# The first scores, row maxima and shift rows of three attentions, moved into the end units of the stage ahead

## The chip, the cores and the metric

The kernel runs on the 8 cores of one Trainium2 chip. Each core computes two of the 16 batches, with no exchange between cores. The metric is the device time of the slowest core, in microseconds (us). TensorE (PE) multiplies, its weight load is shown apart (PEld), VectorE is DVE, ScalarE is ACT, GpSimd is POOL, SyncE (SP) issues DMAs. Each engine runs its own instructions strictly in order and waits on semaphores.

## What is computed

Two decoder layers on x (16 x 256 x 128), with layer norms after each part. In short:

```
x = layernorm(x + attention_rope(x))            # 16 heads of 8, 256 keys      stage "rope"
x = layernorm(x + attention(x, ctx))            # 16 heads of 64, 1601 keys    stage "wide"
x = layernorm(x + x @ W.T + pooled(x) @ disha)  # feed-forward                 in "wide"
x = layernorm(x + attention_chunked(x))         # 16 heads of 8, 256 keys      stage "chunked"
x = layernorm(x + attention(x, ctx))            # 16 heads of 8, 1601 keys     stage "cross"
x = layernorm(x + mixture_of_8_experts(x))      #                              stage "moe"
```

The softmax subtracts the row maximum of rough (f16) scores. The kernel therefore computes for each group of heads first rough scores and their maxima, then turned scores with the maxima already subtracted, then their exponentials and the weighted sums.

## The kernel before

**Stages and blocks.** Each stage is one block of the program: at its end all five engines meet at a barrier (lines L867 and L1338 are where the blocks of `attention8` and `wide_attention` are opened and closed), and no engine begins the next stage before the last has arrived. Stages are rope, wide, chunked, cross, moe, in this order; `attention8` is run for rope, chunked and cross, `wide_attention` for wide.

**Groups.** In an `attention8` stage a batch has 4 groups of 4 heads, in wide 8 groups of 2 heads. For group G:
- `scores` (PE, L914, L918, L1375): rough scores in chunks, each into a score bank of PSUM: 4 chunks in rope and chunked, 32 in cross (3 banks in turn), 16 in wide (2 banks). They need the group's keys and queries.
- `maxima` (DVE, L1114, L1117, L1580): one TENSOR_REDUCE for each chunk, which frees its bank. After the last chunk three small operations (L1122 to L1128, L1584 to L1590) write minus the maximum into the tile `minus_max` or `wide_MX`.
- `max_rows` (PE, L927, L1383) turns them; `add_max` (DVE, L1137, L1598) puts these shift rows into the queries. In the kernel's lists this pair is ("MT", g).
- `scoresT` (PE, L937; L1396 and L1397 in wide), which needs the shift rows, `exps` (ACT, L1025, L1499), `weigh` (PE, L950, L1409), and, in wide, sums of the exponentials on POOL (L1545, L1548).

Within a stage the maxima run one or two groups ahead of the turned scores. At a stage's start nothing is ahead, so the block opens with all of group 0's chunks, their maxima and the shift rows, and then the first `scoresT`:

```
                for ch in range(CA):
                    scores(0, 0, ch, -1, 0)
                max_rows(-1, 0, ("MT", 7))
```

(wide, PE; DVE has the matching loop of `maxima` and `add_max`, `attention8` has the same two loops.)

**Order of the rest.** All further work is a list of units: `units(...)` for each group, whose units are shared out between the `scoresT` steps, and `post` after the last group. Each engine walks the same list and does its part of each unit. End units of a batch are FG (the last group's output is turned and divided), EO and EW (output projection; DVE then adds and takes the layer norm's statistics), EN (DVE normalizes, after POOL's power in `root`); wide has FT, FW, FN for the feed-forward. A stage also makes operands of the next one "beside" its own: X (x is turned), Q (queries, L366, L406, L621, L697), K and V, T (values). For the queries of cross SP copies each group of `cross_QC` into the tile `queries_apart` by 4 DMAs (`spread_queries`, L579). Units that need a PSUM bank take the shared banks 5 to 7 in turn (`BankPlan`); a unit's matmul waits until the former user of its bank has been read.

**Ends before.** rope: `mixed` of FG, EO, EW, EN with X, Q0, Q1, Q2 of wide. wide: FG, EW, V0, EN, T0, FT, FW, T1, FN, where V and T are the values of chunked. chunked: `mixed` of FG, EO, EW, EN with X, Q0 to Q3 of cross, while SP spreads 16 pieces.

**Starts before.** wide: SP copies the keys' high parts (`copy_high`, L1351, 4 DMAs). chunked: POOL sets half of `queries_apart` to zero (L1081), then `values` of cross (L443, L445); on DVE the unit W of cross (L487 to L492) cuts cross's weights once five loads that ACT's queue issued (L436) have landed. cross: POOL sets the other half of `values`.

Of the kernel before, what the change touches and what calls it, by code (L numbers as in the profile page):

```python
# [52 lines left out]
class Beside:  # L53
# [5 lines left out]
    def __init__(self, phase, units, made, early=0, last=(), before_act=None, before_pool=None, after_sync=None):  # L59
        self.phase, self.units, self.early, self.last, self.made = phase, units, early, list(last), made  # L60
        self.pe, self.act, self.dve, self.pool = made.pe, made.act, made.dve, made.pool
        self.before_act, self.before_pool, self.after_sync = before_act, before_pool, after_sync

# [694 lines left out]
def attention8(k, kind, w, made, beside=None, also=None, prologue_made=False):  # L758
# [16 lines left out]
    cuts = [NK * c // 4 for c in range(5)]  # L775
    CA = HG * QT * 4 if cross else HG
    score_banks = SCORE_BANKS + (SHARED_BANKS[2],) if cross else SCORE_BANKS
    AB = len(score_banks)
    back = [AB if i >= AB else CA - max(j for j in range(CA) if j % AB == i) + i for i in range(CA)]
# [6 lines left out]
    NO_BANK = ("EL", "EN", "A")  # L786
# [5 lines left out]
    def units(b, g, ahead=False):  # L792
# [16 lines left out]
        return mixed(delayed(u) if ahead else u, besides[1 + b * NG + g])  # L809

    def bank_uses(b, us):

        return [(beside.phase, *u[1]) if u[0] == "beside" else (kind, b, u) for u in us
                if u[0] not in NO_BANK and not (u[0] == "beside" and u[1][1][0] in "WZ")]

# [5 lines left out]
    plan.add(bank_uses(-1, prologue + [("MT", 3)]), banks)  # L821
# [8 lines left out]
    with ExitStack() as c:  # L830
# [13 lines left out]
        mfull = sb("mfull", [128, QT, HG])  # L844
        mpart = sb("mpart", [128, QT, HG, 4])
# [11 lines left out]
        s_full, s_free = sem("scores_full"), sem("scores_maxed")  # L857
        t_full, e_done, pv_done = sem("scoresT_full"), sem("exp_done"), sem("pv_done")
        mx_ready, ot_ready = sem("max_ready"), sem("oT_ready")
# [7 lines left out]
        with nc.Block() as block:  # L867
            @block.sync
            def _(sp):
# [21 lines left out]
                if beside and beside.last:  # L891
# [10 lines left out]
            def _(pe):  # L902
                def scores(G, g, par, ch, setup_at):

                    n = G * CA + ch
                    if ch == 0:
                        made.scores_wait(pe, setup_at + 1, g)
                    if due(n + 1 - back[ch]):
                        pe.wait_ge(s_free, n + 1 - back[ch])
                    out = k.ps[:, score_banks[ch % AB]]  # L910
                    if cross:
                        j, t, part = ch // 8, ch // 4 % 2, ch % 4
                        a, z = cuts[part], cuts[part + 1]
                        last = nc.tensor.matmul(out[:, 0:z - a], QZ[:, par, 4 * g + j, t * 128:t * 128 + 128], KO[:, par, g, a:z],  # L914
                                                start=True, stop=True, skip_group_check=True)
                    else:
                        for t in range(QT):
                            last = nc.tensor.matmul(out[:, t * S:t * S + S], QZ[:, par, 4 * g + ch, t * 128:t * 128 + 128],  # L918
                                                    KO[:, par, g, :], start=True, stop=True, skip_group_check=True)
                    last.then_inc(s_full, 1)  # L920

                def max_rows(b, G, u):

                    pe.wait_ge(mx_ready, G + 1)
                    begin(pe, b, u)
                    for t in range(QT):
                        last = nc.tensor.transpose(M(b, u)[:, t * 64:t * 64 + 64].bitcast(F16), MX[:, t, :], ident16[:])  # L927
                    last.then_inc(filled(b, u), 1)

# [48 lines left out]
                def unit(b, par, u, g):  # L978
# [4 lines left out]
                    elif u[0] == "A":  # L983
                        far = g + u[1] >= 4
                        scores(b * 4 + g + u[1], (g + u[1]) % 4, 1 - par if far else par, u[2], b if far else b - 1)
                    elif u[0] == "MT":
                        max_rows(b, b * 4 + g + 1, u)
                    elif u[0] in ("FG", "EO", "EW"):
                        end(b, b - 1, b * 4 + g - 1, u)
                    elif u[0] not in NO_BANK:  # L990
                        made.pe(pe, b, u)
# [27 lines left out]
            def _(act):  # L1019
# [15 lines left out]
                def unit(b, u):  # L1035
# [5 lines left out]
                    elif u[0] not in ("A", "MT", "FG", "EW", "EL", "EN"):  # L1041
# [63 lines left out]
            def _(dve):  # L1105
                def maxima(G, ch):
                    n = G * CA + ch
                    if ch == 0:
                        if due(G):
                            dve.wait_ge(mx_ready, G)  # L1110
                    dve.wait_ge(s_full, n + 1)
                    if cross:
                        j, t, part = ch // 8, ch // 4 % 2, ch % 4
                        nc.vector.tensor_reduce(mpart[:, t, j, part:part + 1], k.ps[:, score_banks[ch % AB], 0:cuts[part + 1] - cuts[part]],  # L1114
                                                AX.X, ALU.max).then_inc(s_free, 1)
                    else:
# [1034 lines left out]
```

## Time and profile before

| | us |
|---|---|
| median of 3 runs | 884.36 (884.13 to 885.68) |
| the profiled execution | 885.08 |
| span of its slowest core (0) | 883.3 |
| spans of the 8 cores | 878.7 to 883.3 |
| busy: PE / DVE / ACT / POOL | 744.2 / 643.2 / 479.8 / 410.3 |

Between the span and the execution's own time lie 1.8 us. The stages stand in the trace of core 0 at: rope 0 to 140, wide 140 to 528, chunked 528 to 611, cross 611 to 822, moe from there. "Opening" means the stretch from a barrier to the first `scoresT` of the new stage: 140.0 to 152.3 in wide, 527.9 to 533.8 in chunked, 610.7 to 629.5 in cross. The granted TensorE clock is a share of 2.4 GHz.

### The profile page before, as it was taken

Reading aid. Unit: us, or ns where it says so; the run is one execution under the profiler, and the core shown is the slowest. Engines: PE = TensorE matmul, PEld = TensorE weight load, DVE = VectorE, ACT = ScalarE, POOL = GpSimd, SP = SyncE. Lnnn points to the kernel's source line nnn. Section 1 sums busy time; section 2 is a strip of 40 time slices with the busy share of each in tenths; the row PEclk is TensorE's granted clock in tenths of the full one; section 3 lists DMA queues with packets and bytes.
Section 4 is the critical chain, followed back from the end, with each engine's and each line's share of the span. In section 5 each row is a group of like instructions: output and inputs, shape, how many; then the busy total and the mean of one; then the engine's idle time right before and its main releaser. Section 6 shows DMA issues by size and latency. Waiting matters only on the chain. (4 is left out here: it accounts for less than half of the span.)

```text
span 883.3 us, 16055 instructions; the slowest of 8 cores (878.7 to 883.3 us)
## 1 busy us (share of the span) xinstructions
PE 744.2 (84%) x5660; PEld 362.0 (41%) x5660; DVE 643.2 (73%) x1349; ACT 479.8 (54%) x902; POOL 410.3 (46%) x353
## 2 busy tenths in 40 slices
PE   2677885888889999999889956895899999999795
PEld 1434331444444555655545643441233333332342
DVE  2666867788888888788786847886887888881334
ACT  1244671345556666566544401690277777677694
POOL 4712340566666666666667724643022226300363
PEclk9989996899999999999999976896699999999798
DMA  6010003000000000000000000100010002100000
GB/s 179 13 40 6 30 1 110 1 20 20 20 20 19 20 20 20 20 20 19 20 20 20 14 10 28 25 2 12 1 34 29 28 28 63 34 1 1 1 1 12
DMA packets 20077, 21.69 MB, mean 25 GB/s; under 512 B 5108, under 2 KB 14070, under 8 KB 19998
## 3 DMA queue, kind: packets, MB, share of 16 engines
q1 hardware_dynamic: 17360, 18.21, 7.7%
q10 hardware_dynamic: 2638, 2.46, 1.0%
q8 instruction: 45, 0.74, 0.3%
q14 instruction: 34, 0.28, 0.1%
HBM read 12.27 MB, written 0.26 MB: 14 GB/s over the span
## 5 line engine op out<-in xcount | busy, mean ns | idle before, releaser
L1548 POOL TENSOR_TENSOR wide_acc<-wide_acc,exps 128x512 f32<-128x512 f32 (+1 forms) x164 | 209.0, 1274 | 88.6 <-ACT exps L1499 75.5
L1025 ACT ACTIVATE exps<-banks 128x512 f32<-128x512 f32 (+1 forms) x272 | 154.7, 603 | 109.8 <-PE banks L937 107.5
L1499 ACT ACTIVATE exps<-banks 128x512 f32<-128x512 f32 (+1 forms) x208 | 122.3, 597 | 117.9 <-PE banks L1397 109.6
L1580 DVE TENSOR_REDUCE wide_mpart<-banks 128x1 f32<-128x400 f32 (+1 forms) x256 | 138.2, 572 | 47.4 <-PE banks L1375 36.2
L1114 DVE TENSOR_REDUCE cross_mpart<-banks 128x1 f32<-128x400 f32 (+1 forms) x256 | 132.2, 568 | 32.1 <-PE banks L914 28.5
L1409 PE MATMUL banks<-exps,values 128*64 128x256 f32 (+1 forms) x832 | 111.9, 393 | 0.0
L1375 PE MATMUL banks<-keys,wide_Q 128*128 128x400 f16 (+1 forms) x256 | 85.1, 356 | 31.2 <-DVE wide_mpart L1580 22.9
L1396 PE MATMUL banks<-wide_Q,keys 128*128 128x256 f16 (+1 forms) x416 | 103.0, 275 | 0.7 <-DVEq L1599 0.7
L1397 PE MATMUL banks<-wide_Q,wide_whole 128*128 128x256 f16 (+1 forms) x416 | 102.8, 275 | 0.0
L914 PE MATMUL banks<-keys,queries_apart 128*128 128x400 f16 (+1 forms) x256 | 84.7, 365 | 13.1 <-PEq L867 9.0
L300 ACT ACTIVATE keys<-banks 64x512 f16<-64x512 f32 (+1 forms) x128 | 64.0, 500 | 46.9 <-PE banks L272 45.7
L937 PE MATMUL banks<-queries_apart,keys 128*128 128x512 f16 (+1 forms) x208 | 80.0, 391 | 5.5 <-DVEq L1139 2.8
L481 POOL TENSOR_TENSOR keys<-cross_raw,cross_hi 128x512 f16<-128x512 f32 (+1 forms) x32 | 30.2, 947 | 115.6 <-ACT cross_hi L474 115.2
L324 DVE TENSOR_TENSOR keys<-banks,keys 64x512 f16<-64x512 f32 (+1 forms) x128 | 73.5, 574 | 13.7 <-ACTq L301 9.8
L950 PE MATMUL banks<-exps,values 128*32 128x256 f32 (+1 forms) x832 | 67.6, 397 | 0.0
L1409 PEld LDWEIGHTS banks<-exps,values 128*64 128x64 f32 (+1 forms) x832 | 51.5, 137 | 36.6 <-issue 18.4
L1375 PEld LDWEIGHTS banks<-keys,wide_Q 128*128 128x128 f16 x256 | 23.6, 98 | 84.8 <-DVE wide_mpart L1580 55.8
L281 PE MATMUL banks<-wide_wv_parts,contextT 128*128 128x512 f16 (+1 forms) x156 | 44.2, 395 | 10.0 <-DVEq L1151 3.3
L914 PEld LDWEIGHTS banks<-keys,queries_apart 128*128 128x128 f16 x256 | 22.9, 99 | 71.0 <-DVE cross_mpart L1114 48.4
L1396 PEld LDWEIGHTS banks<-wide_Q,keys 128*128 128x128 f16 (+1 forms) x416 | 41.5, 100 | 19.2 <-ACT exps L1499 3.5
L1397 PEld LDWEIGHTS banks<-wide_Q,wide_whole 128*128 128x128 f16 (+1 forms) x416 | 41.4, 100 | 16.1 <-issue 0.4
L304 ACT ACTIVATE values<-banks 128x512 f32<-128x512 f32 (+1 forms) x52 | 30.8, 595 | 28.9 <-PE banks L281 28.6
(231 smaller groups left out, 1134.2 us busy)
## 6 DMA issues: line engine op xcount, KB each, us to landing
wide_whole<-keys SPq DMA_DIRECT2D x32, 200.1 KB, 3.1
moe_whole<-in_moe_w SPq DMA_DIRECT2D x16, 256.0 KB, 3.0
wide_whole<-in_ctx ACTq DMA_DIRECT2D x1, 768.0 KB
wide_whole<-in_ctx SPq DMA_DIRECT2D x1, 768.0 KB
wide_whole<-in_wide_wk ACTq DMA_DIRECT2D x1, 512.0 KB, 5.9
wide_whole<-in_wide_wv ACTq DMA_DIRECT2D x1, 512.0 KB, 8.0
queries_apart<-room SPq DMA_DIRECT2D x32, 16.0 KB, 1.8
room<-in_wide_wq SPq DMA_DIRECT2D x1, 512.0 KB, 3.4
```

Source lines behind the costliest of these rows:

```text
L324: nc.vector.tensor_tensor(K1[o, u[1] % 4, i, a:z], M(b, u)[r, 0:z - a], K1[r, u[1] % 4, i, a:z], ALU.subtract)
L914: last = nc.tensor.matmul(out[:, 0:z - a], QZ[:, par, 4 * g + j, t * 128:t * 128 + 128], KO[:, par, g, a:z], start=True, stop=True, skip_g ...
L937: nc.tensor.matmul(psB[0:kn[kt], i], KO[:, par, g, kt * 128:kt * 128 + kn[kt]], QZ[:, par, 4 * g + 2 * i:4 * g + 2 * i + 2, :], start=True ...
L1025: nc.scalar.activation(P[0:kn[kt], (g * STEPS + s) % 8].rearrange("p j q -> p (j q)"), psB[0:kn[kt], s % 2], ACT.Exp, scale=SCALE).then_in ...
L1114: nc.vector.tensor_reduce(mpart[:, t, j, part:part + 1], k.ps[:, score_banks[ch % AB], 0:cuts[part + 1] - cuts[part]], AX.X, ALU.max).then ...
L1375: nc.tensor.matmul(k.ps[:, SCORE_BANKS[ch % AB], 0:z - a], Q1[:, p % 4, i, t * 128:t * 128 + 128], K1[:, p % 4, i, a:z], start=True, stop= ...
L1396: nc.tensor.matmul(out, K1[:, p % 4, i, ks], Q1[:, p % 4, i, :], start=True, stop=False, skip_group_check=True)
L1397: last = nc.tensor.matmul(out, K2[:, p % 2, i, ks], Q2[:, p % 4, i, :], start=False, stop=True, skip_group_check=True)
L1409: last = nc.tensor.matmul(psO[i * DQ:(i + 1) * DQ, 0:S], V[0:kn[t], t, (2 * p + i) * DQ:(2 * p + i + 1) * DQ], P[0:kn[t], (p * KT + t) % 8 ...
L1499: nc.scalar.activation(P[0:kn[t], (p * KT + t) % 8].rearrange("k i q -> k (i q)"), psB[0:kn[t], (p * KT + t) % 2], ACT.Exp, scale=SCALE).t ...
L1548: nc.gpsimd.tensor_tensor(out[0:kn[t]], out[0:kn[t]], exps_of(p, t)[0:kn[t]], ALU.add).then_inc(p_summed, 1)
L1580: nc.vector.tensor_reduce(mpart[:, t, 1 - i, part:part + 1], k.ps[:, SCORE_BANKS[ch % AB], 0:cuts[part + 1] - cuts[part]], AX.X, ALU.max). ...
```

## The change

For wide, chunked and cross the loops at the block's start are gone. Group 0's chunks (units ("first", ch)) and its shift rows (unit ("turn", ...)) stand in `post` of the stage ahead instead, in orders written out by hand. The functions `scores`, `max_rows`, `maxima`, `add_max` and `copy_high`, with their tiles and semaphores, move out of the blocks into `attention8_rows` and `wide_rows`, unchanged. In rope and chunked X and Q0 of the next stage also move from `post` into the last group's units (`early`). The first four key copies of wide are issued by SP at the end of rope, after the load of the query weights; `wide_MX` is set to zero at rope's start. At the end of chunked the units take two shared banks in turn, not three, since the third is a score bank of cross.

```diff
@@ attention8
+        return u + following.early if following and last and g == 3 else u
...
     if beside:
         post = mixed(post, [("beside", u) for u in beside.last])
+    if following:
+        post = following.order
...
-    plan.add(bank_uses(NB, post), banks)
+    if following:
+        following.rows.used = plan.used[2]
+    plan.add(bank_uses(NB, post), (0, 1) if following and following.rows.phase == "cross" else banks)
...
+                    if rope and following:
+                        following.rows.first_copies(sp)
...
-                for ch in range(CA):
-                    scores(0, 0, 0, ch, -1)
-                max_rows(-1, 0, ("MT", 3))
+                if not first_made:
+                    for ch in range(CA):
+                        rows.scores(pe, 0, 0, 0, ch, -1)
+                    rows.max_rows(pe, -1, 0, ("MT", 3))
@@ attention8_rows
+    def first_scores(pe, ch):
+        if cross and ch == 2 and due(rows.used):
+            pe.wait_ge(k.free[2], rows.used)
+        scores(pe, 0, 0, 0, ch, -1)
@@ wide_attention
-    post = mixed([("FG", 0)] + [u for e in ends for u in e], others[5:])
+    chunks, v = [("first", ch) for ch in range(later_rows.CA)], others[5:]
+    post = ([("FG", 0)] + chunks[:2] + [("EW",)] + chunks[2:] + [v[0], ("turn", "chunked", ("MT", 3)), ("EN",), v[1], ("FT",)]
+            + [v[2], ("FW",), v[3], ("FN",)])
...
-                for ch in range(CA):
-                    scores(0, 0, ch, -1, 0)
-                max_rows(-1, 0, ("MT", 7))
@@ decoder
+                order = [("FG", 0)] + chunks[:3] + [("EO",)] + chunks[3:6] + [("EW",)] + chunks[6:8] + [q[1]] + chunks[8:11] + [("EN",)]
+                following = Following(rows, order + chunks[11:14] + [q[2]] + chunks[14:] + [("turn", "wide", ("MT", 7))], early=[x_turned, q[0]])
...
+        order = [("FG", 0), q[1], ("EO",), q[2], ("EW",)] + chunks[:6] + [("EN",)] + chunks[6:14] + [q[3]] + chunks[14:]
+        following = Following(cross_rows, order + [("turn", "cross", ("MT", 3))], early=[x_turned, q[0]])
```

The program's order shows it at three places (line numbers are each kernel's own; one row can stand for several instructions, x6 for instance). First, PE at the end of rope's last group, before; L961 is FG, L272 the last piece of keys, L950 `weigh`, L361 X, L366 Q0:

```order
L281 MATMUL banks<-wide_wv_parts,contextT 65x512 x3
L937 MATMUL banks<-queries_apart,room 128x512
L950 MATMUL banks<-exps,room 32x256 x4
L961 MATMUL banks<-identity,rope_oT 128x128 x2
L272 MATMUL banks<-contextT,wide_wk_parts 128x65 x3
L950 MATMUL banks<-exps,room 32x256 x4
L361 MATMUL banks<-identity,x 128x128 x2
L961 MATMUL banks<-identity,rope_oT 128x128 x2
L366 MATMUL banks<-room 128x256
```

The same stretch of PE with the change (L1039 FG, L1015 `scoresT`, L1028 `weigh`, L370 X, L375 Q0, L1297 the first chunk of wide):

```order
L290 MATMUL banks<-wide_wv_parts,contextT 65x512 x3
L1039 MATMUL banks<-identity,rope_oT 128x128 x2
L1015 MATMUL banks<-queries_apart,room 128x512
L1028 MATMUL banks<-exps,room 32x256 x4
L281 MATMUL banks<-contextT,wide_wk_parts 128x65 x3
L370 MATMUL banks<-identity,x 128x128 x2
L375 MATMUL banks<-room 128x256
L1028 MATMUL banks<-exps,room 32x256 x4
L1039 MATMUL banks<-identity,rope_oT 128x128 x2
L1297 MATMUL banks<-keys,wide_Q 128x400 x3
```

FG of the last group stands ahead of the last `scoresT` now, and X and Q0 ahead of the last `weigh`. Second, DVE at the end of wide, from EW to EN, before (L709 is V0, L1625 EN):

```order
L1612 TENSOR_TENSOR wide_y<-banks,wide_bo 128x256
L1614 TENSOR_TENSOR wide_y<-wide_y,x 128x256
L132 BN_STATS wide_stats<-wide_y 128x6 x2
L135 BN_AGGR wide_mv<-wide_stats 128x2 x2
L137 TENSOR_SCALAR wide_ve<-wide_mv 128x2
L709 TENSOR_TENSOR room<-banks,chunked_bv 128x8x64
L1625 TENSOR_SCALAR x<-wide_y,wide_mv,wide_rstd 128x128 x2
```

And with the change (L823 maxima of chunked, L831 and L834 minus the maxima, L718 V0 and V1, L843 `add_max`, L1710 EN):

```order
L146 TENSOR_SCALAR wide_ve<-wide_mv 128x2
L823 TENSOR_REDUCE chunked_mfull<-banks 128x2 x2
L831 SCALAR_TENSOR_TENSOR minus_max<-chunked_mfull,zero 128x8
L834 SCALAR_TENSOR_TENSOR minus_max<-chunked_mfull,minus_max 128x8
L718 TENSOR_TENSOR room<-banks,chunked_bv 128x8x64
L843 TENSOR_TENSOR queries_apart<-banks,queries_apart 32x256 x4
L1710 TENSOR_SCALAR x<-wide_y,wide_mv,wide_rstd 128x128 x2
L718 TENSOR_TENSOR room<-banks,chunked_bv 128x8x64
L1704 TENSOR_TENSOR wide_y<-banks,x 128x256
```

Between the statistics and EN stand two maxima, the two small operations and `add_max` besides V0. Third, DVE at the end of chunked with the change, from Q2 on (L706 and L710 one Q, L1204 to L146 EW, L820 maxima of cross, L1214 EN); before, the whole end was without the L820 rows, and these stood as one row of 32 behind the barrier:

```order
L1204 TENSOR_TENSOR chunked_y<-banks,chunked_bo 128x256
L1206 TENSOR_TENSOR chunked_y<-chunked_y,x 128x256
L820 TENSOR_REDUCE cross_mpart<-banks 128x1 x6
L1214 TENSOR_SCALAR x<-chunked_y,chunked_mv,chunked_rstd 128x128 x2
L820 TENSOR_REDUCE cross_mpart<-banks 128x1 x8
L706 TENSOR_SCALAR cross_hi<-banks,cross_bq,cross_lo 128x256
L710 SCALAR_TENSOR_TENSOR cross_QC<-banks,cross_bq,cross_hi 128x256
L820 TENSOR_REDUCE cross_mpart<-banks 128x1 x18
```

The maxima of cross now follow EW, with EN and Q3 between them.

## Rows read from the trace of the kernel before

**Rows 1.** Busy time by stretch: length, then PE, PEld, DVE, ACT, POOL, clock, DMA, GB/s.

```profile
527.90:538.90 11.00, 4.08 (x15) 1.47 (x15) 9.00 (x15) 0.60 (x1) 9.65 (x3) 0.50 0.24 72
597.00:610.80 13.80, 4.10 (x18) 2.27 (x18) 7.01 (x22) 1.11 (x3) 0.83 (x2) 0.78 0.07 19
610.80:629.50 18.70, 15.55 (x35) 3.47 (x35) 17.21 (x39) 0.00 (x0) 5.97 (x2) 0.50 0.00 1
```

**Rows 2.** Timeline, opening of wide: start, length, engine, line, operation [idle before <- releaser].

```profile
140.50 0.83 PE L1375 MATMUL banks<-keys,wide_Q 128*128 128x400 f16 x2 [5.07 <-PEq L867]
141.03 9.36 DVE L1580 TENSOR_REDUCE wide_mpart<-banks 128x1 f32<-128x400 f32 x16 [0.38 <-PE banks L1375]
152.34 0.39 PE L1396 MATMUL banks<-wide_Q,keys 128*128 128x256 f16 x1 [0.71 <-DVEq L1599]
```

**Rows 3.** Timeline, end of rope.

```profile
129.04 0.41 PE L961 MATMUL banks<-identity,rope_oT 128*128 128x128 f32 x2 [0.63 <-DVEq L325]
...
129.60 0.64 PE L950 MATMUL banks<-exps,room 128*32 128x256 f32 x8
...
132.82 0.42 DVE L406 TENSOR_TENSOR wide_Q<-banks,wide_Q 64x256 f16<-64x256 f32 x1 [1.02 <-ACTq L381]
...
134.33 0.42 DVE L406 TENSOR_TENSOR wide_Q<-banks,wide_Q 64x256 f16<-64x256 f32 x1 [0.19 <-issue]
...
139.34 0.60 DVE L1166 TENSOR_SCALAR x<-rope_y,rope_mv,rope_rstd 128x128 f32<-128x128 f32 x2
```

**Rows 4.** Timeline, end of wide.

```profile
517.81 0.42 DVE L1612 TENSOR_TENSOR wide_y<-banks,wide_bo 128x256 f32<-128x256 f32 x1 [5.66 <-PE banks L1431]
...
519.82 1.00 DVE L709 TENSOR_TENSOR room<-banks,chunked_bv 128x512 f32<-128x512 f32 x1
...
520.97 0.60 DVE L1625 TENSOR_SCALAR x<-wide_y,wide_mv,wide_rstd 128x128 f32<-128x128 f32 x2
...
521.02 0.63 PE L619 MATMUL banks<-identity,room 128*128 128x128 f32 x4 [2.29 <-DVEq L713]
...
522.61 0.60 PE L1446 MATMUL banks<-wide_wf,wide_x1T 128*128 128x128 f32 x2 [0.52 <-ACT wide_x1T L1514]
```

**Rows 5.** Timeline, opening of chunked.

```profile
528.73 2.69 DVE L1117 TENSOR_REDUCE chunked_mfull<-banks 128x2 f32<-128x512 f32 x4 [1.19 <-PE banks L918]
...
529.78 0.45 ACTq L436 DMA_DIRECT2D cross_bv<-in_cross_bv  x1
...
531.37 5.65 POOL L443 MEMSET values<- 128x6656 f32 x1
...
532.48 1.19 DVE L1137 TENSOR_TENSOR queries_apart<-banks,queries_apart 32x256 f16<-32x256 f16 x4 [0.49 <-PE banks L927]
...
533.78 3.26 DVE L487 TENSOR_SCALAR cross_lob<-cross_bk,cross_lo 128x4 f32<-128x4 f32 x1
...
538.92 2.09 DVE L1117 TENSOR_REDUCE chunked_mfull<-banks 128x2 f32<-128x512 f32 x3 [0.18 <-issue]
```

**Rows 6.** DMA issues in 527 to 534: KB each, median us from issue to landing.

```profile
cross_bv<-in_cross_bv ACTq DMA_DIRECT2D x1, 256.0 KB, 3.3
```

**Rows 7.** Timeline, end of chunked.

```profile
598.71 0.54 DVE L697 TENSOR_SCALAR cross_hi<-banks,cross_bq,cross_lo 128x256 f16<-128x256 f32 x1 [0.19 <-PE banks L621]
...
599.35 0.48 DVE L701 SCALAR_TENSOR_TENSOR cross_QC<-banks,cross_bq,cross_hi 128x256 f16<-128x256 f32 x1
...
599.95 10.07 SPq L579 DMA_DIRECT2D queries_apart<-cross_QC  x16
...
605.80 0.60 DVE L1166 TENSOR_SCALAR x<-chunked_y,chunked_mv,chunked_rstd 128x128 f32<-128x128 f32 x2
```

**Rows 8.** Timeline, opening of cross, and POOL's first keys in its body.

```profile
611.39 15.49 DVE L1114 TENSOR_REDUCE cross_mpart<-banks 128x1 f32<-128x400 f32 x32 [4.99 <-PE banks L914]
...
629.49 0.61 PE L937 MATMUL banks<-queries_apart,keys 128*128 128x512 f16 x1 [1.31 <-DVEq L1139]
...
645.45 1.16 POOL L481 TENSOR_TENSOR keys<-cross_raw,cross_hi 128x512 f16<-128x512 f32 x1 [28.56 <-ACT cross_hi L474]
```

More of the change, by code:

```diff
@@ L62, in __init__ @@
         self.before_act, self.before_pool, self.after_sync = before_act, before_pool, after_sync
+class Following:
+    def __init__(self, rows, order, early=()):
+        self.rows, self.order, self.early = rows, order, list(early)
 class BankPlan:
@@ L767, in attention8 @@
+def attention8(k, kind, w, made, rows, beside=None, also=None, prologue_made=False, first_made=False, following=None):
     nc, ident, ident16, minus_half, plan = k.nc, k.ident, k.ident16, k.minus_half, k.plan
@@ L773, in attention8 @@
     SCALE = float(DH) ** -0.5
[L775 to L779, printed above, removed]
+    CA = rows.CA
     banks = (0, 1) if cross else (0, 1, 2)
@@ L902, in _ @@
             def _(pe):
[L903 to L928, printed above, removed]
                 def scoresT(b, G, g, par, s):
@@ L1040, in unit @@
                         nc.scalar.activation(OT[:], M(b, u)[:, 0:S], ACT.Copy).then_inc(freed(b, u), 1)
[L1041 removed]
+                    elif u[0] not in ("A", "MT", "FG", "EW", "EL", "EN", "first", "turn"):
                         made.act(act, b, u)
@@ L1181, in _ @@
                         made.dve(dve, -1, u)
-                for ch in range(CA):
-                    maxima(0, ch)
-                add_max(-1, 0, 0, ("MT", 3))
+                if not first_made:
+                    for ch in range(CA):
+                        rows.maxima(dve, 0, ch)
+                    rows.add_max(dve, -1, 0, 0, ("MT", 3))
                 def body(b, par):
@@ L1217, in wide_attention @@
+def wide_attention(k, w, made, rows, later, later_rows):
     nc, ident, ident16, minus_half, plan = k.nc, k.ident, k.ident16, k.minus_half, k.plan
@@ L1221, in wide_attention @@
     SCALE = float(DQ) ** -0.5
-    cuts = [NK * c // 4 for c in range(5)]
-    CA = HB * QT * 4
-    AB = len(SCORE_BANKS)
-    back = [AB if i >= AB else CA - max(j for j in range(CA) if j % AB == i) + i for i in range(CA)]
+    CA = rows.CA
     VS = [[0, 4, 7, 10, 13], [0, 5, 9, 13]]
@@ L1258, in bank_uses @@
     def bank_uses(b, us):
-        return [("chunked", -1, u[1]) if u[0] == "beside" else ("wide", b, u) for u in us if u[0] not in NO_BANK]
-    post = mixed([("FG", 0)] + [u for e in ends for u in e], others[5:])
+        return [("chunked", -1, u[1]) if u[0] == "beside" else (u[1], -1, u[2]) if u[0] == "turn" else ("wide", b, u)
+                for u in us if u[0] not in NO_BANK]
+    chunks, v = [("first", ch) for ch in range(later_rows.CA)], others[5:]
+    post = ([("FG", 0)] + chunks[:2] + [("EW",)] + chunks[2:] + [v[0], ("turn", "chunked", ("MT", 3)), ("EN",), v[1], ("FT",)]
+            + [v[2], ("FW",), v[3], ("FN",)])
     banks = (0, 1, 2)
-    plan.add(bank_uses(-1, [("MT", 7)]), banks)
     for b in range(NB):
@@ L1456, in unit @@
                         q = p + u[1]
-                        scores(b * 8 + q, q % 8, u[2], -1 if b == 0 and q < 3 else b if p else b - 1, b if q < 8 else b + 1)
+                        rows.scores(pe, b * 8 + q, q % 8, u[2], -1 if b == 0 and q < 3 else b if p else b - 1, b if q < 8 else b + 1)
                     elif u[0] == "MT":
-                        max_rows(b, b * 8 + p + 1, u)
+                        rows.max_rows(pe, b, b * 8 + p + 1, u)
                     elif u[0] in ("FG", "EW", "FT", "FW"):
                         end(b, b * 8 + p - 1, u)
+                    elif u[0] == "first":
+                        later_rows.first_scores(pe, u[1])
+                    elif u[0] == "turn":
+                        later_rows.first_max_rows(pe)
                     elif u[0] not in NO_BANK:
                         made.pe(pe, b, u)
-                for ch in range(CA):
-                    scores(0, 0, ch, -1, 0)
-                max_rows(-1, 0, ("MT", 7))
                 def body(b):
```

324 lines of the change are left out of this document (202 added, 122 removed).

## The prediction

> **What bounds the kernel now.** I read the page first. PE is busy for 84% of the span and DVE for 73%, so neither fills it, and the slices show where the holes are: at the starts of wide, chunked and cross the granted clock stands near half and ACT and POOL do nothing. Busy time by stretch puts numbers to it [rows 1]: in the 18.7 us that open cross DVE is busy for 17.2, and in the 11 us from the start of chunked for 9.0, while ACT has 0.0 and 0.6. So these stretches belong to DVE, which takes maxima one chunk after the other, with nobody else able to go on. The timeline gives each opening [rows 2]: in wide DVE's 16 maxima take 9.36 us, from 141.03 to 150.39, and the first turned scores follow at 152.34. The openings last 12.3, 5.9 and 18.7 us, 37 in all. That is what the change aims at. What decides is another matter: the maxima need DVE wherever they stand, so moving them gains only the time in which DVE was idle in the stage ahead, and costs whatever they push back there. All stages meet at barriers, so the three places can be worked out apart and added; the bodies between them keep their instructions and shift as a whole.
>
> **Rope to wide.** Before, DVE runs one piece with hardly a gap from 132.82: Q0 and Q1 (1.51 us each, from 132.82 to 134.33), EW, Q2, EN, until 139.94 [rows 3]. The barrier costs 0.56 (PE starts at 140.50) and the first matmul 0.53 more, so the maxima start at 141.03 [rows 2]. Now the same work and the 16 maxima form one piece, and the 1.1 us of the gap go. Three things are added.
> - It starts later. FG of the last group waits for its bank until 129.04 [rows 3], and it now stands ahead of the last `scoresT`; then come the last exponentials, X, Q0 and only after them the last `weigh`, which ran at 129.60. Walking this list with the lengths of the trace, ACT's copy of Q0 ends at about 132.9 and DVE takes Q0 at 133.1; the division in FG (0.6), which used to lie in a gap ahead of Q0, comes after it. The first maximum starts near 135.2.
> - From there: 16 maxima 9.36, EW 2.0 (517.81 to 519.82 in wide [rows 4]; I take the same length), Q1 and Q2 3.0, EN 0.6. That is 15.0, so the last maximum ends at 150.2 at best, where it ended at 150.39.
> - Handovers. With two score banks DVE has at most two chunks in stock, 1.17 us. EO, EW and the queries stand between chunks on PE. Q2 takes about 0.6 on PE, 0.8 on ACT and 0.4 of waits, so DVE loses some 0.7; EO and EW some 0.3 each, smaller ones 0.3. Bounds are 0 and 2.3; I take 1.6, since the walk gives a stall at each of them.
> Behind the last maximum come 1.95 us to the turned scores (150.39 to 152.34), and now the barrier stands between: 0.5 more. 150.2 + 1.6 + 1.95 + 0.5 = 154.25, against 152.34. **Term: +1.9** (0.3 to 2.6). The four key copies that SP issues earlier cost nothing: their keys are made in rope's last groups, and the first user comes more than 10 us behind; without that cover one landing, some 3 us, would show. Clearing `wide_MX` moves to a start where DVE waits anyway.
>
> **Wide to chunked.** Here the end is a chain: EW, statistics, POOL's power, EN, FT, FW, statistics, FN. Before, DVE has only V0 (1.00 us) between the statistics (519.82) and EN (520.97), and that is hidden by POOL [rows 4]. Chunks 0 and 1 lie under EW's 5.66 us wait of DVE and cost nothing, though their keys are made by POOL only about a microsecond before. But between statistics and EN now also stand two maxima (2 x 0.69, as 2.09 for three), the two small operations (0.55; with the turn they take 1.06, from 531.42 to 532.48) and `add_max` (1.19 + 0.07) [rows 5]: 3.2 us, and EN starts near 524.15. Then T0, which stood ahead of FT, stands between FT and FW, and it needs V1, which DVE does behind EN: 524.85 + 1.0 + 0.2 = 526.05, T0 itself 0.63, so FW starts at 526.65, where it started at 522.61 [rows 4]. The barrier comes **4.0** later.
> What does the opening of 5.9 us give back? PE can turn scores at once. But DVE's next work in chunked is the unit W. Its L487, 128x4 elements, took 3.26 us from 533.78 and ended at 537.04, 0.02 from the end of POOL's fill of `values` (531.37 + 5.65 = 537.02); the maxima of the next group follow at 538.92 [rows 5]. So DVE was held by that fill, and the opening lay in its shadow. The fill is placed by POOL's own list, 3.45 us behind the barrier, and is not moved. Nor can W slip in ahead: its last load is issued at 529.78 and lands 3.3 us later [rows 6], 5.2 behind the barrier. DVE will take up the maxima 11.0 us behind the barrier as before, and PE, which runs one `scoresT` and two chunks and then waits for DVE, with it. **Term: +4.0.** The lower bound is DVE not held: free at 5.2 + 0.2 + 1.9 (537.04 to 538.92) = 7.3 instead of 11.0, which gives +0.3. The upper is 5.0, with a handover of 0.3 at each of three units.
> The trace shows in the same fill `add_max` (L1137) at its usual length, 4 in 1.19 us [rows 5], and L487 held. The Trainium skill, page "SBUF — State Buffer", section "Who interferes with whom", tells the two apart: tensor_scalar and cast can use both of VectorE's port pairs, one of which is GpSimd's, and whichever of the two engines issued first keeps it for a whole instruction; a tensor_tensor with one SBUF input does not compete. By that rule the row repeats itself in the new kernel, since the fill still issues first, and the term is +4.0; if the row's 3.26 us had another reason it would be +0.3.
>
> **Chunked to cross.** Before, DVE ends EN at 606.40, but SP issues 16 pieces from 599.95 to 610.02, so the barrier opens at 610.8 [rows 7]; the 32 maxima run from 611.39 to 626.88, and 2.61 us later come the turned scores, at 629.49 [rows 8]. Now the first chunk needs only group 0's four pieces. X and Q0 move ahead of the last `weigh`, which makes Q0 (0.54 + 0.48 with its gap, 1.12 [rows 7]) ready at about 599.4 instead of 599.83; four pieces at 0.63 are issued by 602.0, and land by 605.3 even at the 3.3 us of the larger load of rows 6. DVE meanwhile does FG, Q1, Q2, EW; with two banks in turn Q2 waits until Q1 is read and EW stands behind it, so DVE is free at about 605.5, a microsecond later than EW ended before. Then 15.49 (maxima) + 0.6 (EN) + 1.1 (Q3) + 0.2 = 17.4 gives 622.9, and 2.61 + 0.5 for the barrier 626.0. **Term: -3.4**, mostly the wait for SP. Bounds: -5.1, if the maxima can start with the landed pieces at 603.8; -1.9, if PE's detours cost 0.3 in each of five places. SP's last four pieces follow Q3, near 614, and end by 617, covered. POOL's fill of `values` now starts at the barrier and ends 6 us into the body; POOL's first keys come 16.0 us behind the first turned scores (645.45 against 629.49 [rows 8]), so it is covered, and maxima read PSUM through the fill unharmed: they ran during it before.
>
> **Sum.** 1.9 + 4.0 - 3.4 = +2.5 us. Against the profiled execution (span 883.3 and 1.8 around it, 885.1) that is 887.6; it stands 0.7 above the median, and the forecast goes by the median: 884.4 + 2.5 = **886.9**.
>
> **Rivals.**
> - DVE is not held by POOL at the start of chunked. Term 0.3 instead of 4.0: 883.2, no change. For it: the row's cause is inferred from two ends that meet. Against: they meet within 0.02 us, and 4 columns are too little work for 3.26 us.
> - The chains fill their holes. At the end of chunked DVE is idle for 13.80 - 7.01 = 6.8 us [rows 1], and near the end of wide it waits 5.66 us in one piece [rows 4]. If all that is moved fell into such holes and pushed nothing, the terms were 0, 0 and -5.1: 879.3, faster. It decides at EN of wide: if EN starts within 0.5 us of its old distance from the statistics. Against: DVE works its list in order, and `add_max` stands ahead of EN in it.
> - Handovers cost less than I take: 0.3, 4.0 and -5.1, sum -0.8: 883.6, no change.
> - Handovers cost more, 2.6, 5.0 and -1.9, sum +5.7: 890.1. For it: the half clock in the openings [rows 1] makes PE's detours long.
> - The change not doing what it says is excluded by the order of instructions.
>
> **How the numbers follow.** The forecast has 0.50, with a range of its own of 885.4 to 888.9. DVE not held 0.12, all in holes 0.10, cheap handovers 0.15, dear ones 0.13. The range for 8 in 10 reaches down to the two cases without change and up to the dear one: 882.5 to 890.0, leaving out the case at 879.3 and a few edges. This kernel's measurement tells about 0.2% (1.8 us) from no change. Faster by more (below 882.6): 0.12. Within: the two cases near 883 and a tenth of the forecast's, 0.30. Slower: 0.58.
>
> **What the next profile would show.** First step: wide's first turned scores 14 to 15 us behind rope's old barrier (154), with single waits of DVE for PE among the 16 maxima. Second: the barrier before chunked comes 4 us later measured from EW's start, EN about 3.2 us farther from the statistics, and L496 (the former L487) again takes over 3 us and ends with POOL's fill; next maxima 11 us behind the barrier. Third: cross's maxima start at about 605.5 of the old time, SP's first four pieces well ahead of them, and the barrier opens behind `add_max`, 3.4 us earlier than the turned scores stood. What would make it wrong: EN of wide not pushed, or L496 short.

## The result and the profile after

The changed kernel takes 887.6 us (median of 6 runs, 887.16 to 889.53) against 884.3 before: the ratio is 1.0039, interval [1.0028, 1.0050], so it is slower by 3.4 us. The profiled execution took 887.43 us, its span 885.3. Executions in which the cores of one die show a lower clock, with a time that is 1% or more longer, occur with most of the kernels and are left out of all ratios here.

The head of its page, with busy time and then the 40 slices:

```profile
span 885.3 us, 16054 instructions; the slowest of 8 cores (879.4 to 885.3 us)
...
PE 740.0 (84%) x5660; PEld 363.1 (41%) x5660; DVE 643.4 (73%) x1349; ACT 480.1 (54%) x902; POOL 410.0 (46%) x353
...
PEclk9989995899999999999999966898699999998898
```

PE's and DVE's shares are what they were, 84 and 73%. The totals say nothing of the cause; the stages do. The table has the distance between points that both kernels have, as a mean over the eight cores, since one core's row can be off by a microsecond or two. "Reciprocal" is its end.

| from, to | before | after | difference | predicted |
|---|---|---|---|---|
| X of rope to the last reciprocal of wide (opening of wide and its body) | 381.44 | 382.92 | +1.48 | +1.9 |
| that reciprocal to the barrier ahead of chunked (end of wide) | 16.32 | 20.60 | +4.28 | +4.0 |
| barrier to DVE's next maxima in chunked | 11.00 | 11.01 | +0.01 | 0 |
| those maxima to cross's first turned scores | 90.33 | 87.08 | -3.25 | -3.4 |
| from there to the start of the stage behind cross | 191.88 | 192.02 | +0.14 | 0 |

The sum is +2.66 where I had +2.5. The measured 3.4 is more. Part of it is that the time is that of the slowest core: over the executions of the changed kernel that core's span stands 2.8 us above the mean of the eight, and 2.0 above it in the 19 of the kernel before that were timed beside the first experiments. I had no term for that.

**End of rope.** Timeline of the changed kernel, core 6; each row has start, length, engine, line, operation, tiles, count, and in brackets the idle time ahead of it with what ended it. These answer to [rows 2, 3]; L1315 are the maxima, L415 a query unit, L1204 the start of EW on DVE.

```profile
128.95 0.41 PE L370 MATMUL banks<-identity,x 128*128 128x128 f32 x2
...
133.96 1.76 DVE L1315 TENSOR_REDUCE wide_mpart<-banks 128x1 f32<-128x400 f32 x3
...
138.01 0.42 DVE L1204 TENSOR_TENSOR rope_y<-banks,rope_bo 128x256 f32<-128x256 f32 x1 [0.35 <-PE banks L1052]
...
147.87 0.42 DVE L415 TENSOR_TENSOR wide_Q<-banks,wide_Q 64x256 f16<-64x256 f32 x1 [1.17 <-ACTq L390]
...
149.32 1.06 DVE L1315 TENSOR_REDUCE wide_mpart<-banks 128x1 f32<-128x400 f32 x2
...
152.80 0.37 PE L1509 MATMUL banks<-wide_Q,keys 128*128 128x256 f16 x1 [1.19 <-PEq L970]
```

The first maximum starts 5.0 us behind X, the last ends at 150.38, 21.4 us behind it, and the turned scores follow 23.9 us behind it, where before that took 22.2 on core 0. Over the eight cores the turned scores follow 23.7 us behind X, where before it was 22.15. DVE's stalls in the row of maxima are short except one of 1.17 us at a query unit, which waits for ACT's piece of it.

**End of wide and opening of chunked**, the same view, for [rows 4, 5]. L823 are chunked's maxima, L831 and L834 the two small operations, L843 `add_max`, L718 the value units V0 and V1, L1710 EN and then FN, L452 POOL's fill of `values`.

```profile
518.54 0.42 DVE L1697 TENSOR_TENSOR wide_y<-banks,wide_bo 128x256 f32<-128x256 f32 x1 [4.26 <-PE banks L1544]
...
520.56 1.28 DVE L823 TENSOR_REDUCE chunked_mfull<-banks 128x2 f32<-128x512 f32 x2
520.73 0.71 POOL L1666 TENSOR_TENSOR wide_rstd<-wide_ve,minus_half 128x2 f32<-128x2 f32 x1 [9.44 <-DVE wide_ve L146]
521.93 0.19 DVE L831 SCALAR_TENSOR_TENSOR minus_max<-chunked_mfull,zero 128x8 f16<-128x8 f32 x1
...
522.59 1.02 DVE L718 TENSOR_TENSOR room<-banks,chunked_bv 128x512 f32<-128x512 f32 x1
...
523.75 1.19 DVE L843 TENSOR_TENSOR queries_apart<-banks,queries_apart 32x256 f16<-32x256 f16 x4
525.06 0.60 DVE L1710 TENSOR_SCALAR x<-wide_y,wide_mv,wide_rstd 128x128 f32<-128x128 f32 x2
...
525.79 1.02 DVE L718 TENSOR_TENSOR room<-banks,chunked_bv 128x512 f32<-128x512 f32 x1
527.00 1.09 PE L628 MATMUL banks<-identity,room 128*128 128x128 f32 x4 [0.56 <-DVEq L722]
...
532.25 0.60 DVE L1710 TENSOR_SCALAR x<-wide_y,wide_mv,wide_rstd 128x128 f32<-128x128 f32 x2 [0.82 <-POOL wide_rstd L1666]
533.23 3.52 POOL L1164 MEMSET queries_apart<- 128x4096 f16 x1 [1.01 <-POOLq L1486]
...
536.68 5.65 POOL L452 MEMSET values<- 128x6656 f32 x1
538.64 3.72 DVE L496 TENSOR_SCALAR cross_lob<-cross_bk,cross_lo 128x4 f32<-128x4 f32 x1 [5.78 <-DMA cross_bv<-in_cross_bv]
...
544.24 2.09 DVE L823 TENSOR_REDUCE chunked_mfull<-banks 128x2 f32<-128x512 f32 x3 [0.19 <-issue]
544.99 0.61 PE L800 MATMUL banks<-room,queries_apart 128*128 128x256 f16 x2 [10.48 <-DVE chunked_mfull L823]
```

POOL has the power ready at 521.44 and EN starts at 525.06, since two maxima, two small operations, V0 and `add_max` stand ahead of it. Then T0 (L628) starts at 527.00, held until V1 is through. And the opening that was moved brings nothing: DVE is idle for 5.78 us, 5.41 of them behind the barrier, then L496, four elements a row, takes 3.72 us and ends at 542.36, where POOL's fill ends at 542.33. The maxima go on 11.0 us behind the barrier (533.23 to 544.24), as in [rows 5].

**End of chunked**, for [rows 7, 8]:

```profile
604.21 17.29 SPq L588 DMA_DIRECT2D queries_apart<-cross_QC  x16
...
607.90 0.68 PE L796 MATMUL banks<-keys,queries_apart 128*128 128x400 f16 x3 [0.47 <-DMA queries_apart<-cross_QC]
...
610.36 2.97 DVE L820 TENSOR_REDUCE cross_mpart<-banks 128x1 f32<-128x400 f32 x6
...
619.15 8.76 DVE L820 TENSOR_REDUCE cross_mpart<-banks 128x1 f32<-128x400 f32 x18
...
630.83 0.59 PE L1015 MATMUL banks<-queries_apart,keys 128*128 128x512 f16 x1 [1.64 <-PEq L970]
```

PE's first chunk follows 3.7 us behind SP's first issue, with four pieces landed. From 610.36 DVE has no gap over 0.2 us until the last maximum, and the barrier waits for `add_max`, no longer for SP, whose last issue ends at 621.50.

### The profile page after: what moved, and what is told of

It is laid out like the page before. It is cut to its first block and busy times, and to the rows that moved or that the text cites. A ratio compares the mean times of both kernels' runs of the same rounds, so it can differ in the third digit from the quotient of the medians.

```text
span 885.3 us, 16054 instructions; the slowest of 8 cores (879.4 to 885.3 us)
## 1 busy us (share of the span) xinstructions
PE 740.0 (84%) x5660; PEld 363.1 (41%) x5660; DVE 643.4 (73%) x1349; ACT 480.1 (54%) x902; POOL 410.0 (46%) x353
## 5 line engine op out<-in xcount | busy, mean ns | idle before, releaser
L1315 DVE TENSOR_REDUCE wide_mpart<-banks 128x1 f32<-128x400 f32 (+1 forms) x256 | 138.4, 572 | 47.2 <-PE banks L1297 35.8
L820 DVE TENSOR_REDUCE cross_mpart<-banks 128x1 f32<-128x400 f32 (+1 forms) x256 | 132.5, 569 | 27.2 <-PE banks L796 23.2
L1297 PE MATMUL banks<-keys,wide_Q 128*128 128x400 f16 (+1 forms) x256 | 84.5, 355 | 30.0 <-DVE wide_mpart L1315 26.2
L796 PE MATMUL banks<-keys,queries_apart 128*128 128x400 f16 (+1 forms) x256 | 82.7, 358 | 9.5 <-DVE cross_mpart L820 7.2
L1015 PE MATMUL banks<-queries_apart,keys 128*128 128x512 f16 (+1 forms) x208 | 79.8, 392 | 6.0 <-ACT exps L1108 2.3
L1028 PE MATMUL banks<-exps,values 128*32 128x256 f32 (+1 forms) x832 | 68.6, 403 | 0.0
L1297 PEld LDWEIGHTS banks<-keys,wide_Q 128*128 128x128 f16 x256 | 23.7, 99 | 82.1 <-DVE wide_mpart L1315 57.5
```

Source lines behind the costliest of these rows:

```text
L1015: nc.tensor.matmul(psB[0:kn[kt], i], KO[:, par, g, kt * 128:kt * 128 + kn[kt]], QZ[:, par, 4 * g + 2 * i:4 * g + 2 * i + 2, :], start=True ...
L1297: nc.tensor.matmul(k.ps[:, SCORE_BANKS[ch % AB], 0:z - a], Q1[:, p % 4, i, t * 128:t * 128 + 128], K1[:, p % 4, i, a:z], start=True, stop= ...
L1315: nc.vector.tensor_reduce(mpart[:, t, 1 - i, part:part + 1], k.ps[:, SCORE_BANKS[ch % AB], 0:cuts[part + 1] - cuts[part]], AX.X, ALU.max). ...
```

## The experiments

Each kernel has a switch for each of the three places: at a place that is off, its rows stand behind the barrier as before. Ratios are to the kernel before, timed beside each, with a 95% interval; the time behind a ratio is the ratio times the median of the kernel before beside it (884.1 to 884.5 us).

**Each place alone.** The edits, of which each kernel leaves one in force:

```diff
-                attention8(k, "rope", ..., following=following, ...
+                attention8(k, "rope", ..., following=following if MOVE_WIDE else None, ...
...
+    if not MOVE_CHUNKED:
+        post = mixed([("FG", 0)] + [u for e in ends for u in e], others[5:])
...
-        attention8(k, "chunked", ..., first_made=True, following=following, ...
+        attention8(k, "chunked", ..., first_made=MOVE_CHUNKED, following=following if MOVE_CROSS else None, ...
...
-        attention8(k, "cross", ..., first_made=True, also=weights)
+        attention8(k, "cross", ..., first_made=MOVE_CROSS, also=weights)
```

> Only the opening of cross is moved into the end of chunked; wide and chunked open as before. My theory, that the three places add up (sum +2.5 forecast, of which this one -3.4; between the two traces it measures -3.25 from chunked's next maxima to cross's first turned scores), gives 884.3 - 3.3 = 881.0 us, and the barrier before cross no longer waits for SP's sixteen pieces. Rival 'the openings are hidden anyway and the gain was an offset of the other moves': 884.3. Rival 'the chains fill their holes': 884.3 - 5.1 = 879.2.

Measured: 0.9964 [0.9952, 0.9976], 881.1 us. Maxima of chunked to cross's turned scores: 87.50 us against 90.33.

> Only the opening of chunked is moved into the end of wide. My theory: from EW on VectorE to the next maxima in chunked it grows from 21.07 to 25.7 us as in the changed kernel, since EN starts 3.3 us farther from the statistics and VectorE resumes 11.0 us behind the barrier as before: 884.3 + 4.6 = 888.9 us, all of the loss and more. Rival 'the chains fill their holes': EN keeps its old distance and the time is 884.3. Rival 'the loss comes of all three moves together': about 886.

Measured: 1.0068 [1.0051, 1.0085], 890.3 us. Reciprocal to barrier 20.56 us (+4.24), barrier to maxima 11.01.

> Only the opening of wide is moved into the end of rope. My theory: first turned scores of wide 1.1 us later (as between the two traces), so 884.3 + 1.1 = 885.4 us; up to 886.2 by the forecast's +1.9. Rival 'the chains fill their holes': 884.3 or less.

Measured: 1.0002 [0.9991, 1.0013], 884.5 us. X to the last reciprocal of wide 382.36 us (+0.92).

So -3.2, +6.0 and +0.2 us by the time, sum +3.0, where all three together are +3.4: the places are independent within the intervals, as the prediction took for granted. The rivals fall for cross and for chunked. For wide the time alone can't tell: its interval, 883.5 to 885.4 us, reaches from below the rival's 884.3 to my 885.4. There the trace decides, since the first turned scores come 1.5 us farther behind X on the mean of the cores (23.67 against 22.15), so the row of maxima did push them back. Only one of three moves pays.

For chunked the time says more (+6.0) than the stages' mean (+4.24). Over its executions the mean of the eight spans is 884.4 us, before 880.1: +4.3, as the stages say. But the slowest core stands 4.1 us above that mean, where before it is 2.0. In the profiled execution the cores part at the end of wide. On four of them PE's 32 multiplies of EW take 6.4 to 6.5 us and the barrier stands 21.7 us behind the reciprocal; on the other four they take 3.8 to 5.1 us and it is 19.1 to 20.4. The spans are 884.1 to 889.0 us in the first four and 880.3 to 884.0 in the others. The view by stretch over these multiplies shows the granted clock (length, busy time of PE, PEld, DVE, ACT and POOL with counts, clock, DMA share, GB/s), first core 4, then core 7:

```profile
512.90:519.40 6.50, 6.46 (x34) 6.43 (x35) 1.29 (x2) 0.00 (x0) 0.00 (x0) 0.57 0.00 0
510.10:514.10 4.00, 3.93 (x35) 3.90 (x36) 1.29 (x2) 0.00 (x0) 0.00 (x0) 1.00 0.00 0
```

So the cores spread with the clock that they are granted there; why it differs between them is open.

**Is DVE held by POOL's fill?** All three moves stay, and POOL waits:

```diff
     def set_values(pool, b):
+        if b == 0:
+            pool.wait_ge(w_cut, 1)
```

> All three moves as in the changed kernel (887.6), and GpSimd's fill of the values at the start of chunked waits until VectorE has done its unit W. My theory, that L496 (the former L487; 3.7 us long, ending with the fill) is held by that fill: it now takes under 0.5 us, the maxima resume some 7.3 us behind the barrier instead of 11.0, and the time falls by 3.7 to 883.9 us; GpSimd's first keys come 19 us behind the barrier and leave room for the later fill. Rival 'the length of L496 has another reason': L496 stays over 3 us, the resume stays at 11 or moves later, 887.6 or more.

Measured: 0.9990 [0.9980, 1.0001], 883.4 us, 4.3 below the changed kernel. In its timeline (core 2, barrier at 532.53):

```profile
532.53 3.52 POOL L1167 MEMSET queries_apart<- 128x4096 f16 x1 [1.01 <-POOLq L1493]
537.54 0.23 DVE L499 TENSOR_SCALAR cross_lob<-cross_bk,cross_lo 128x4 f32<-128x4 f32 x1 [5.38 <-DMA cross_bv<-in_cross_bv]
...
539.29 5.65 POOL L455 MEMSET values<- 128x6656 f32 x1 [3.25 <-DVEq L505]
539.39 2.09 DVE L826 TENSOR_REDUCE chunked_mfull<-banks 128x2 f32<-128x512 f32 x3 [0.19 <-issue]
```

The same instruction takes 0.23 us. The maxima resume 7.06 us behind the barrier, against 11.01. This is the prediction's lower bound of the second term, made real: with the changed kernel's +4.28 at the barrier it is +4.28 - 3.94 = +0.3 us.

**The same without any move:**

> Nothing is moved, the three openings stand as before; only GpSimd's fill of the values at the start of chunked waits for VectorE's unit W. My theory (the fill holds the 128x4 instruction): it takes 0.23 us instead of 3.3, the maxima resume 8 us behind the barrier instead of 11, and the time is 884.3 - 3.2 = 881.1 us. Rival 'the wait only pays once the opening is moved': 884.3.

Measured: 0.9960 [0.9947, 0.9973], 880.5 us; 0.23 us and 7.66 us. The fill cost the kernel before 3.3 us at this place, with nobody having moved anything.

**By which way does it hold DVE?** Two more edits, nothing moved, fill at its old place:

```diff
-            nc.vector.tensor_scalar(lob[:], bk[:], lo[:, 0:1], None, ALU.mult)
+            nc.vector.tensor_tensor(lob[:], bk[:], lo[:, 0:1].to_broadcast([128, NG]), ALU.mult)
...
-                nc.vector.tensor_copy(parts[:, 0], m[:])
+                nc.vector.tensor_tensor(parts[:, 0], m[:], m[:], ALU.max)
```

> Nothing is moved and GpSimd's fill starts as before; only the three instructions of VectorE's unit W that have one tensor input (a multiply by a column and two copies to float16) are written as tensor_tensor instructions with the same results. Theory 'the fill holds VectorE's copies and tensor_scalar through a port that both engines use': the two-input forms run beside the fill, L496 (as in the changed kernel) takes about 0.2 us and the copies 0.7 and 0.3, the maxima resume about 8.5 us behind the barrier instead of 11, and the time is near the 0.996 of before that the waiting fill gave: 881 to 882 us. Rival 'the fill holds whatever VectorE reads or writes in SBUF': the first of them ends with the fill again and the time is 884.3.

Measured: 0.9957 [0.9942, 0.9972], 880.7 us, maxima 7.97 us behind the barrier. Timeline:

```profile
530.32 5.65 POOL L453 MEMSET values<- 128x6656 f32 x1
...
532.73 0.16 DVE L497 TENSOR_TENSOR cross_lob<-cross_bk,cross_lo 128x4 f32<-128x4 f32 x1
532.81 0.68 DVE L499 TENSOR_TENSOR cross_wk_parts<-cross_wk 128x512 f16<-128x512 f32 x1
```

All of it runs within the fill, which keeps its own 5.65 us. The other edit cuts the fill:

```diff
-        nc.gpsimd.memset(VA[:, b], 0.0)
+        for t in range(0, CKT, 2):
+            nc.gpsimd.memset(VA[:, b, t:min(t + 2, CKT)], 0.0)
```

> Nothing is moved; only GpSimd's fill (6656 columns in one instruction, 5.65 us) is cut into seven instructions of at most 1024 columns, some 0.9 us each. Theory 'an instruction keeps the port for its own length': VectorE's 128x4 instruction waits for at most one piece, 0.2 to 0.9 us instead of 3.3, each of the two copies may wait for one more, and the pieces of the fill are spread in turn; maxima resume about 9 us behind the barrier, 882 to 883 us. Rival 'the whole row of fills is kept': 3.3 us and 884.3.

Measured: 0.9974 [0.9961, 0.9986], 882.2 us, maxima 9.05 us behind the barrier. Timeline of core 4:

```profile
530.05 6.25 POOL L454 MEMSET values<- 128x1024 f32 x7
...
532.71 1.00 DVE L498 TENSOR_SCALAR cross_lob<-cross_bk,cross_lo 128x4 f32<-128x4 f32 x1 [0.37 <-DMA cross_bv<-in_cross_bv]
532.85 1.13 DVE L500 CAST cross_wk_parts<-cross_wk 128x512 f16<-128x512 f32 x1
533.90 1.05 DVE L500 CAST cross_wv_parts<-cross_wv 128x128 f16<-128x128 f32 x1
```

The first instruction waits for at most one piece (it takes 0.24 to 1.06 us over the cores), and the small cast, 0.22 us where nothing is in its way, shows that a later instruction is held again. So beside a fill, which only writes, the form of DVE's instruction and the length of POOL's decide: a multiply by a column and a cast are held, a two-input instruction is not. `add_max` fits in, with one input from PSUM and one from SBUF: 1.19 us within the fill [rows 5] and 1.19 outside it in the changed kernel (at 523.75). That is what the Trainium skill, page "SBUF — State Buffer", section "Who interferes with whom", states: copies, casts and tensor_scalar can take the port pair shared with GpSimd, and whoever has it keeps it for the whole instruction. The runs agree with their 3.72, 0.23, 0.16 and 1.00 us.

**What pushes the end of wide?** Only chunked is moved, in another order of the end units:

```diff
-    post = ([("FG", 0)] + chunks[:2] + [("EW",)] + chunks[2:] + [v[0], ("turn", "chunked", ("MT", 3)), ("EN",), v[1], ("FT",)]
-            + [v[2], ("FW",), v[3], ("FN",)])
+    post = ([v[0], ("FG", 0)] + chunks[:2] + [("EW",), v[1], ("EN",), v[2], ("FT",)] + chunks[2:]
+            + [("FW",), v[3], ("turn", "chunked", ("MT", 3)), ("FN",)])
```

> Only the opening of chunked is moved, as in the run with chunked alone (1.0068 of before), but in another order in the end of wide: the two value units keep their places of before (V0 ahead of FG, V1 ahead of EN, T0 ahead of FT), chunks 2 and 3 stand between FT and FW and the turn with its add_max behind FW and T1. My theory (the cost is what stands between the statistics and EN, and T0's place): EN is back at 3.2 us behind EW's start, FN comes about 10 to 11 us behind it instead of 13.4, the maxima resume 11.0 us behind the barrier as ever, so 884.3 + 1.0 to 2.0, about 885.8 us. Rival 'the early chunks 0 and 1 or the moved body cost': 888 or more.

Measured: 0.9996 [0.9986, 1.0007], 883.7 us, 6.4 below the same move in the change's order (by the ratios) and 2.1 below what I had said. I call this the cheaper order. EN comes 3.51 us behind EW's start on DVE (3.16 before, 6.49 with chunked alone), FN 9.65 (9.09 and 13.37). The half-way order:

```diff
+    post = ([v[0], ("FG", 0)] + chunks[:2] + [("EW",)] + chunks[2:] + [v[1], ("turn", "chunked", ("MT", 3)), ("EN",), v[2], ("FT",)]
+            + [("FW",), v[3], ("FN",)])
```

> Only the opening of chunked is moved, in the order of the change, but with V0 back ahead of FG, V1 in V0's place, and T0 ahead of FT instead of behind it. My theory: EN stays pushed by 3.3 us (6.5 behind EW's start), and only T0's share goes: FN comes 12.4 us behind EW's start instead of 13.4, so about 1 us less than the run with chunked alone (1.0068 of before, 890.3): 889.2 us. Rival 'T0 waiting for V1 is the larger part': 887 or less.

Measured: 1.0035 [1.0023, 1.0047], 887.2 us. EN at 6.20 us, FN at 12.59. So from EW to FN 0.8 us of the 4.3 come of T0's place and that of the value units, and 3.0 of what stands ahead of EN, of the size I had expected; the other 0.5 is not split. But the time is 2.0 below what I had said, near the rival's 887. The rest lies ahead of EW's start on DVE, where I had no term: from the last reciprocal of wide to EW on DVE it is 6.26 us before, 6.22 with chunked alone, 5.07 here and 4.76 in the cheaper order. The difference is PE's 32 multiplies of EW. The kernel before on core 0, its timeline and then the view by stretch (length, busy time of PE, PEld, DVE, ACT and POOL with counts, granted clock, DMA share, GB/s):

```profile
512.23 5.47 PE L1431 MATMUL banks<-wide_wo,queries_apart 128*128 128x128 f32 x32 [2.48 <-DVEq L1608]
```

```profile
512.20:517.70 5.50, 5.47 (x36) 5.35 (x40) 0.00 (x0) 0.00 (x0) 0.00 (x0) 0.69 0.00 0
```

The cheaper order on core 1, the same two views:

```profile
508.55 3.84 PE L1551 MATMUL banks<-wide_wo,queries_apart 128*128 128x128 f32 x32 [0.52 <-DVEq L1705]
```

```profile
508.50:512.40 3.90, 3.85 (x37) 3.73 (x40) 1.29 (x2) 0.00 (x0) 0.00 (x0) 1.00 0.02 4
```

At a mean of 0.69 of full speed the 32 take 5.47 us, at 1.00 they take 3.84. Ahead of them PE was idle for 2.48 us in the one and 0.52 in the other, where the two early chunks fill the gap. But that alone isn't it: with chunked alone the gap is short too (0.38 to 0.95 us), and only one core of eight has 3.84; in the cheaper order six have, in the half-way order four, before none (5.19 to 6.77). What else of the order sets the level stays open.

**Together:**

> The opening of cross moved and the fill of chunked waiting for W, wide and chunked opened as before. If the two add up: 884.3 - 3.2 - 3.2 = 877.9 us, the fastest of all kernels here. Rival 'they share a gain' (the fill, later, collides with something that cross's opening needs): 881.

Measured: 0.9938 [0.9926, 0.9950], 878.6 us, a little above the sum: the two add up, within the interval.

> The opening of chunked moved in the cheaper order (0.9996 of before by itself), the opening of cross moved, and GpSimd's fill waiting for W; wide opened as before. By the parts: 0.57 us to the barrier before chunked, the maxima resume 8.0 us behind FN's start instead of the 8.6 of the run with cross moved and the waiting fill (0.9938 of before), so the two cancel: 878.9 us, the same as that run within 0.15%. Rival 'with the fill out of the way the earlier turned scores are worth the 5 us by which they come earlier': 874.

Measured: 0.9925 [0.9912, 0.9939], 877.9 us. The barrier to the maxima takes 7.52 us. The rival's 874 falls: turned scores that come 5 us earlier are not worth 5 us. That this kernel and the one above are the same within their intervals is what I had said, but by other parts. The barrier comes 0.5 us earlier than in the kernel above, not 0.6 later, as EW's 32 multiplies take 4.47 us in the mean against 5.84; and the maxima resume 8.5 us behind FN's start, not 8.0.

> The opening of cross moved, W in its two-input forms, the fill as before. If W's forms are worth what the waiting fill is worth: about 0.994 of before, 878.5 to 879.5 us. Rival 'the fill holds VectorE all the same': 881.

Measured: 0.9942 [0.9928, 0.9955], 879.4 us.

The three can't be told apart, and each beats the kernel before (by 5 to 6.6 us) and, by the ratios, the changed one (by 8.6 to 10).

## Why the prediction came out

The forecast was 886.9 us, slower, and the time was 887.6. Step by step:

- **Rope to wide, +1.9.** Mis-sized: the stages show +1.48 in the changed kernel and +0.92 with wide alone, whose time shows +0.2 (-0.8 to +1.1). The term of the sum that was too large is the handovers. In the mean of the cores the first maximum starts 5.0 us behind X as worked out and the last one ends 16.3 later, which is 15.0 of work and 1.3 of handovers, where I took 1.6; the turned scores follow 2.4 behind that, as worked out. So they stand 23.7 behind X (24.1 worked out, 22.15 before). The body behind gives back 0.1 us in the changed kernel and 0.6 with wide alone; kernels that open wide as before differ there by up to 0.5 among themselves, so nothing can be read from that.
- **Wide to chunked, +4.0.** +4.28 in the stages, +4.24 alone. EN was pushed by 3.34 us (6.50 against 3.16 behind EW's start) where I had 3.2, and FN by 4.60. T0 waits for V1, as worked out, at 527.00. One thing in my text is wrong, in the orders given ahead of the prediction too: the unit that DVE ran at 519.82 before [rows 4] was V1, and I called it V0. V0 had run before FG, whose division starts with L1605:

```profile
507.67 1.02 DVE L709 TENSOR_TENSOR room<-banks,chunked_bv 128x512 f32<-128x512 f32 x1 [0.17 <-PE banks L613]
509.88 1.76 DVE L1605 RECIPROCAL wide_rsum<-banks 128x256 f32<-128x256 f32 x1 [1.20 <-PE banks L1422]
```

In the new order V0 stands where V1 stood and V1 comes behind EN, which is why T0 has to wait; the distances don't change by the name. The step also missed what sits between the two: the clock that PE has during EW, on which 1.2 to 1.5 us hang in the two other orders. In the changed kernel it happened to matter little, 5.32 us for the 32 multiplies in the mean against 5.64.
- **The opening in the fill's shadow.** Held in each of its parts: 11.01 us behind the barrier as before, L496 ending with the fill, and 7.06 with the fill out of the way where I had worked out 7.3. The rival "DVE is not held" had the right price for a wrong condition: the kernel in which POOL waits is at 883.4, it said 883.2.
- **Chunked to cross, -3.4.** -3.25, and -2.83 by the stages and -3.2 by the time alone. My own figures give -3.5 (629.49 to 626.0). From X of cross to its first turned scores it is -2.9 in the changed kernel and -2.8 alone: X to the first maximum is 9.1 us where I had 8.6, and from there 20.5 as worked out. The other 0.4 of the -3.25 lies in the body ahead of X, where I had no term and where cross alone shows 0.1. The wait for SP's sixteen pieces was what went.
- **Additivity.** +3.0 from the three alone, +3.4 together.

That the sum came within a microsecond owes something to luck: 0.4 too much in the first place stands against 0.3 too little in the second, and 0.5 too much gain in the third was nearly made up in a stretch that I had not worked out. The spread of the cores, which is in the time and not in the sum, was not foreseen.

## What to carry to other kernels

Work that is moved over a barrier is worth only what its engine idles there, and costs whatever stands behind it in that engine's order; here one place of three paid, and it was the one where something other than the moved work (sixteen DMA issues) had held the barrier. Before an opening is moved, look at what the engine does next behind it: where that is pinned to something with its own start (a fill, a load), the opening is free already, and moving it gains nothing: here it cost 6.0 us in one order and nothing in another. And a tiny instruction that takes microseconds and ends with another engine's long one is worth more than the move: one wait on the long one, or another form of the small one, brought 0.4% by itself.

## What was unexpected in the hardware

- In one execution of the changed kernel EW's 32 multiplies take 3.84 us on two cores, 5.5 to 5.7 on five and 6.77 on one; the order of a few units ahead of them moved the mean over the cores from 5.64 us (before) to 4.15 (the cheaper order).
- A 128x512 cast from float32 written as a two-input maximum of the tensor with itself takes 0.68 us beside the fill; the cast takes 0.42 in the kernel whose fill waits, but in the kernel before it can't end until 0.27 us after the held L487. The dearer form makes the faster kernel there.
- Seven fills of at most 1024 columns take 6.25 us where one of 6656 takes 5.65. On every core one of the seven takes 1.22 to 1.24 us beside DVE's casts, where the undisturbed ones of the same size take 0.95: this fits a hold in the other direction as well.
